# The first layer's routing inside its attention, and the third layer's loads and knots

## The edit

The router of the first layer becomes part of the attention's steps. Group g's four hidden chunks are made in steps 4g + 6 to 4g + 9, one in each, into the first half or the second of the scores' PSUM tile; its logits (rows are tokens now, with the bias by a product of its own) in step 4g + 9; the two choices in 4g + 10; the places, with a running sum over groups, in 4g + 11 and 4g + 12; its eight scatters in steps 4g + 13 to 4g + 15. After the attention VectorE finishes the two weights of each token. The loop of two steps is unrolled. The weights of the first four expert blocks are asked for in step 32.

In the third layer keys and hat count on one semaphore and the factors on another; the keys go onto the knots first and through the projection after that; the bias, put onto the knots once, is added by VectorE instead of a product on TensorE; and the second product of the next tile stands between the two halves of the key gather. The loads of keys come from rows instead of columns. Some other semaphores are merged, and the merged one of the first inputs counts the attention's weights and the context together.

```diff
-        def steps(eng, lag, step, ahead=0):
-
-            first = lag + 1
-            last = first + (NT - ahead - first) // 2 * 2
-            for u in range(first):
-                step(u, u % 2)
-            with eng.Fori(0, (last - first) // 2) as i:
-                u = i * 2 + first
-                step(u, first % 2)
-                step(u + 1, (first + 1) % 2)
-            for u in range(last, NT + lag):
+        def steps(step, last):
+
+            for u in range(last):
                 step(u, u % 2)
...
+        def router_hidden_pe(pe, u):
+            for first, lag in ((0, 6), (1, 7), (2, 8), (3, 9)):
+                g = group_at(u, lag)
+                if g is None:
+                    continue
+                if g == 0 and first == 0:
+                    pe.wait_ge(sem["w0_loaded"], 16)
+                pe.wait_ge(sem["xt_tile_ready"], (g + 1) * GT)
+                pe.wait_ge(sem["scores_centred"], min(u + 1, NT))
+                if 4 * g + first:
+                    pe.wait_ge(sem["hidden_relu_ready"], 4 * g + first)
+                pe.sem_inc(sem["pe_passed"], 1)
+                for c in (first,):
+                    pe.matmul(S0[:, 512 * (c % 2):512 * (c % 2) + 512],
+                              view(slab0, WF0, "rw1")[:, c * P:(c + 1) * P], xt_sb[:, g * GW:(g + 1) * GW],
+                              start=True, stop=True).then_inc(sem["hidden_full"], 1)
...
+        def router_logits_pe(pe, u):
+            g = group_at(u, 9)
+            if g is not None:
+                pe.wait_ge(sem["hidden_relu_ready"], 4 * g + 4)
+                if u >= NT + 2:
+                    pe.wait_ge(sem["xt_tile_ready"], NT)
+                if g:
+                    pe.wait_ge(sem["route_copied"], 2 * g)
+                pe.sem_inc(sem["pe_passed"], 1)
+                pe.matmul(ROUTER_LOGITS, const("ones")[0:1, :],
+                          rows_sb[0:1, ROWS["rb2"][0]:ROWS["rb2"][1]].unsqueeze(1).broadcast_to([1, GT, E]),
+                          start=True, stop=False)
+                for k in range(GT):
+                    for c in range(4):
+                        i = pe.matmul(ROUTER_LOGITS[:, k * E:(k + 1) * E], hid0[c][:, k * P:(k + 1) * P],
+                                      view(slab0, WF0, "rw2")[:, c * E:(c + 1) * E], start=False,
+                                      stop=k == GT - 1 and c == 3)
+                i.then_inc(sem["logits_t_full"], 1)
+            g = group_at(u, 11)
+            if g is not None:
+                pe.wait_ge(sem["mask_ready"], MASK0[0] + g + 1)
+                pe.wait_ge(sem["route_copied"], 2 * g + 1)
+                pe.sem_inc(sem["pe_passed"], 1)
+                pe.matmul(ROUTER_PLACES, const("before"), mask0, start=True, stop=False)
+                for k in range(1, GT):
+                    pe.matmul(ROUTER_PLACES[:, k * E:], const("ones"), mask0[:, 0:(GT - k) * E], start=False, stop=False)
+                pe.matmul(ROUTER_PLACES, const("ones"), sum0.unsqueeze(1).broadcast_to([P, GT, E]), start=False,
+                          stop=True).then_inc(sem["prefix_ready"], 1)
...
+        def router_hidden_act(act, u):
+            for first, lag in ((0, 6), (1, 7), (2, 8), (3, 9)):
+                g = group_at(u, lag)
+                if g is None:
+                    continue
+                if g:
+                    act.wait_ge(sem["logits_t_full"], g)
+                for c in (first,):
+                    act.wait_ge(sem["hidden_full"], 4 * g + c + 1)
+                    act.sem_inc(sem["act_passed"], 1)
+                    act.activation(hid0[c], S0[:, 512 * (c % 2):512 * (c % 2) + 512], ACT.Relu,
+                                   bias=col("rb1")[:, c:c + 1]).then_inc(sem["hidden_relu_ready"], 1)
...
+        def router_dve(dve, u):
+            if u == 0:
+                dve.memset(sum0, 0.0).then_inc(sem["carry_steps"], 1)
+            n = [0]
+
+            def link(ins):
+                ins.then_inc(sem["carry_steps"], 1)
+                n[0] += 1
+                dve.wait_ge(sem["carry_steps"], n[0])
...
+            def choose(values, k, here):
+                best, ranks = best0[:, k, here], ranks0[:, k, here]
+                w = wide0[:, 0:GT * E]
+                link(dve.tensor_reduce(best, tiles(values), AX.X, ALU.max))
+                link(dve.tensor_tensor(tiles(w), tiles(values), wide(best), ALU.is_ge))
+                link(dve.tensor_tensor(tiles(w), tiles(w), rank, ALU.mult))
+                link(dve.tensor_reduce(ranks, tiles(w), AX.X, ALU.max))
+                link(dve.tensor_tensor(tiles(picked0[k]), rank, wide(ranks), ALU.is_equal))
+
+            g = group_at(u, 10)
+            if g is not None:
+                here = slice(g * GT, (g + 1) * GT)
+                n[0] = 1 + STEPS0 * g
+                dve.wait_ge(sem["route_copied"], 2 * g + 1)
+                choose(logits0, 0, here)
+                link(dve.scalar_tensor_tensor(second0, picked0[0], -3.0e38, logits0, ALU.mult, ALU.add))
+                choose(second0, 1, here)
+                dve.tensor_tensor(mask0, picked0[0], picked0[1], ALU.add).then_inc(sem["mask_ready"], 1)
+            g = group_at(u, 12)
+            if g is not None:
+                here = slice(g * GT, (g + 1) * GT)
+                n[0] = 1 + STEPS0 * g + 11
+                dve.wait_ge(sem["route_copied"], 2 * g + 2)
+                for k in range(2):
+                    link(dve.tensor_tensor(wide0[:, k * GT * E:(k + 1) * GT * E], places0, picked0[k], ALU.mult))
+                eight = placed0[:, :, here]
+                index = index0.rearrange("p (k t) -> p k t", k=2)
+                spare = const("spare").rearrange("p (k t) -> p k t", k=2)[:, :, here]
+                link(dve.tensor_reduce(eight, wide0.rearrange("p (k t e) -> p k t e", k=2, e=E), AX.X, ALU.add))
+                link(dve.scalar_tensor_tensor(index, ranks0[:, :, here], -float(CAP0), eight, ALU.mult, ALU.add))
+                link(dve.tensor_tensor(index, index, spare, ALU.subtract))
+                link(dve.scalar_tensor_tensor(index, eight, float(CAP0), index, ALU.is_lt, ALU.mult))
+                link(dve.tensor_tensor(slot0_sb.rearrange("p (k t) -> p k t", k=2)[:, :, here], index,
+                                       const("spare_slot").rearrange("p (k t) -> p k t", k=2)[:, :, here], ALU.add))
+                link(dve.tensor_reduce(count0, mask0.rearrange("p (t e) -> p e t", e=E), AX.X, ALU.add))
+                link(dve.tensor_tensor(sum0, sum0, count0, ALU.add))
+                assert n[0] == 1 + STEPS0 * (g + 1)
...
+        def router_pool(pool, u):
+            for k in range(GT):
+                g = group_at(u, 13 + min(k, 2))
+                if g is None:
+                    continue
+                t = g * GT + k
+                if t == 0:
+                    pool.wait_ge(sem["slots_zeroed"], 16)
+                pool.wait_ge(sem["rows_kept"], t + 1)
+                pool.wait_ge(sem["carry_steps"], 1 + STEPS0 * (g + 1) - 2)
+                for c in range(2):
+                    pool.indirect_dma_start(slots_x, at_rows(slot0_sb[:, c * NT + t:c * NT + t + 1]),
+                                            xn_sb[:, t * D:(t + 1) * D], None).then_inc(sem["rows_scattered"], 16)
+            if u == NT:
+                for b in range(4):
+                    pool.dma_start(wblks[0][b], experts0[b * BW // CAP0 * P:(b * BW // CAP0 + 1) * P, :]).then_inc(
+                        sem[f"weights_gathered_{b}"], 16)
...
+                    if router_relus(u - 1):
+                        pe.wait_ge(sem["hidden_relu_ready"], router_relus(u - 1))
...
+                router_hidden_pe(pe, u)
...
+                router_logits_pe(pe, u)
+            steps(step, NT + 8)
...
+                router_dve(dve, u)
+            steps(step, NT + 9)
...
+                router_hidden_act(act, u)
...
+                router_copies_act(act, u)
...
+                router_pool(pool, u)
+            steps(step, NT + 12)
...
         def load_keys(queue, t, k):
-            queue.dma_start(keys_sb[k], ctx_pairs[:, bass.ds(t * P, P)]).then_inc(sem[f"hats_loaded_{k}"], 16)
+            queue.dma_start(keys_sb[k], ctx_pairs[bass.ds(t * P, P), :]).then_inc(sem[f"hats_loaded_{k}"], 16)
 
         def load_factors(queue, t, k):
             for half in range(2):
                 queue.dma_start(fac[k][32 * half:32 * half + 16, :],
                                 fac_d[bass.ds(t * 2, 2), half * (NSAMP // 2):(half + 1) * (NSAMP // 2)].rearrange(
-                                    "b (h k) q -> h b (k q)", k=NK)).then_inc(sem[f"hats_loaded_{k}"], 16)
+                                    "b (h k) q -> h b (k q)", k=NK)).then_inc(sem[f"excess_loaded_{k}"], 16)
...
         def a2_pe(pe):
-            def gather(u, kind):
-                for s in range(2):
+            def gather(u, kind, sides=(0, 1)):
+                for s in sides:
                     for hl in range(2):
```

(163 more changed lines are left out.)

126 lines of the change are left out of this document (42 added, 84 removed).

## What the kernel has to compute

```python
def L0_ffn(x, rw1, rb1, rw2, rb2, ew1, eb1, ew2, eb2):     # E = 8 experts, K = 2, CAP = 512
    logits = relu(x @ rw1 + rb1) @ rw2 + rb2               # router: 128 -> 512 -> 8
    vals, ids = top_k(logits, K)
    probs = softmax(vals)
    m = one_hot(ids.reshape(N * K), E)
    pos = cumsum(m, axis=0) - 1                            # place of a choice in its expert's queue
    keep = pos_tok < CAP
    disp = zeros(E, CAP, 128).at[ids_f, pos_c].add(xr * keep)
    h = relu(disp @ ew1 + eb1)
    eo = h @ ew2 + eb2
    y = eo[ids_f, pos_c] * (probs_f * keep)
...
def L2_xattn(k, v, q, mask, ...):                          # H = 16 heads, NK = 5 sampled keys each
    K = k @ Wk.T + bk;  V = v @ Wv.T + bv;  Qp = q @ Wq.T + bq
    off = Qp @ Woff.T + boff
    ix = place(off, mask)                                  # a real place among the keys
    i0 = floor(ix);  w1 = ix - i0;  w0 = 1 - w1
    sk = 0.5 * (w0 * gather(K, i0) + w1 * gather(K, i0 + 1))
    sv = 0.5 * (w0 * gather(V, i0) + w1 * gather(V, i0 + 1))
    attn = softmax(Qh . sk / sqrt(HD))
    return (attn . sv) @ Wo.T + bo
```

## Baseline

| what | before |
|---|---|
| median of 3 executions | 2511.26 us (2498.97 to 2511.62) |
| the profiled execution, its time | 2503.01 us |
| its span | 2501.2 us |
| TensorE busy | 1859.5 us (74%) |
| VectorE busy | 1288.2 us (52%) |
| ScalarE busy | 833.0 us (33%) |
| GpSimd busy | 998.3 us (40%) |
| first layer's attention, 100 to 420 us: busy TensorE, VectorE, ScalarE, GpSimd | 306.34, 218.00, 85.76, 143.19 of 320 us |
| third layer's attention, 1420 to 1680 us: the same | 244.07, 149.37, 190.01, 130.50 of 260 us |

### One profiled run, no edit

One profiled execution on the slowest core, in us unless ns is written; L12 is line 12 of the kernel. 1 busy time (PEld: TensorE's weight loads), 2 busy tenths in 40 slices (PEclk: granted clock), 3 DMA queues, 4 the chain that ended last, 5 costly groups with the idle time before them and its releaser, 6 DMA issues.

```text
span 2501.2 us, 47876 instructions
## 1 busy us (share of the span) xinstructions
PE 1859.5 (74%) x17198; PEld 1290.7 (52%) x17198; DVE 1288.2 (52%) x2963; ACT 833.0 (33%) x1428; POOL 998.3 (40%) x1630
## 2 busy tenths in 40 slices
PE   5999998810912888777955699995788857887691
PEld 4787887300901666545843243432455535666591
DVE  5666666030145566533479355552666657666211
ACT  2222222300401555421212577771122224444240
POOL 0444444036163557620241145453011146786324
PEclk9999999965955999889977799996899979889796
DMA  9600000011545000021723577761000000000372
GB/s 313 188 0 0 0 0 1 0 58 58 167 52 34 2 4 10 12 101 31 198 73 122 218 301 281 295 264 34 5 0 0 0 1 1 8 9 10 118 205 85
DMA packets 126579, 203.72 MB, mean 81 GB/s; under 512 B 24160, under 2 KB 107232, under 8 KB 121568
## 3 DMA queue, kind: packets, MB, share of 16 engines
q1 hardware_dynamic: 108880, 147.61, 17.0%
q0 software_dynamic: 17408, 53.84, 8.9%
q10 hardware_dynamic: 144, 0.34, 0.0%
HBM read 157.19 MB, written 44.56 MB: 81 GB/s over the span
## 4 chain that ended last, share of the span: by engine, by line
PE 38%; issue 19%; POOL 16%; DVE 15%; ACT 5%; DMA 5%; SPq 1%; POOLq 1%; DVEq 0%; ACTq 0%
PE ps L1928 4%; PE ps L1895 3%; PE ps L1908 2%; POOL slots_x L2097 2%; DMA arena<-fac_d 2%; PE ps L918 2%; ACT slab L1439 2%; POOL slab L2108 2%; POOL arena L1150 2%; PE ps L910 2%; PE ps L452 1%; PE ps L471 1%; PE ps L530 1%; PE ps L2230 1%; POOL slab L2113 1%
## 5 line engine op out<-in xcount | busy, mean ns | idle before, releaser
L396 PE MATMUL ps<-const_sb,xns_sb 128*128 128x128 f32 x160 | 39.4, 358 | 181.3 <-POOLq L2130 139.2
L1439 ACT ACTIVATE slab<-slab,const_sb 128x2560 f32<-128x2560 f32 x64 | 155.2, 2427 | 52.0 <-DMA arena<-fac_d 52.0
L1150 POOL TENSOR_TENSOR arena<-arena,rs_sb 128x1024 f32<-128x1024 f32 x64 | 121.6, 1899 | 112.4 <-DVE rs_sb L1098 97.4
L1354 PE MATMUL ps<-slab,arena 128*32 128x320 f32 x2048 | 159.8, 456 | 4.3 <-ACT slab L1439 4.2
L2283 ACT ACTIVATE arena<-ps 128x512 f32<-128x512 f32 (+1 forms) x104 | 62.1, 597 | 264.6 <-PE ps L2220 264.6
L2230 PEld LDWEIGHTS ps<-slab,arena 128*128 128x128 f32 (+1 forms) x832 | 105.5, 192 | 79.0 <-DVE arena L2320 44.5
L1974 ACT ACTIVATE arena<-ps,slab 128x256 f32<-128x256 f32 x160 | 67.2, 471 | 225.9 <-PE ps L1895 224.4
L2084 POOL DMA_INDIRECT slab<-in_experts,wrow_sb x48 | 45.1, 939 | 226.2 <-PE ps L1928 152.0
L918 PE MATMUL ps<-wsa_sb,const_sb 128*128 128x256 f32 x512 | 134.9, 409 | 0.0
L2230 PE MATMUL ps<-slab,arena 128*128 128x128 f32 (+1 forms) x832 | 110.2, 279 | 32.6 <-DVE arena L2320 32.6
L910 PE MATMUL ps<-const_sb,arena 128*128 128x128 f32 x512 | 78.1, 302 | 67.3 <-POOL arena L1150 66.7
(11 more groups left out here) (309 smaller groups left out, 4749.3 us busy)
## 6 DMA issues: line engine op xcount, KB each, us to landing
slab<-pos_d SPq DMA_DIRECT2D x32, 2560.0 KB
regions<-zeros_sb SPq DMA_DIRECT2D x1, 19456.0 KB, 71.5
slab<-in_experts POOLq DMA_DIRECT2D x16, 578.0 KB, 4.3
arena<-regions SPq DMA_DIRECT2D x48, 128.0 KB, 4.5
regions<-slab SPq DMA_DIRECT2D x48, 128.0 KB, 1.9
slots_x<-zeros_sb SPq DMA_DIRECT2D x1, 3072.0 KB, 27.3
slab<-in_wa SPq DMA_DIRECT2D x1, 2304.0 KB, 14.2
ctx_sb<-in_ctx_t SPq DMA_DIRECT2D x1, 2048.0 KB, 19.2
```

The lines of the kernel that those rows point to most:

```text
L1150: pool.tensor_tensor(e, e, rs_sb[:, (2 + t % 2) * H:(3 + t % 2) * H].unsqueeze(2).broadcast_to([P, H, S]), ALU.mult).then_inc(sem["probs_r ...
L1354: i = pe.matmul(GATHERED[2 * kind + s][32 * a:32 * a + 32, :], kvw[u % 2][:, at:at + 32], hat[u % 3][:, h * NK * S:(h + 1) * NK * S], star ...
L1439: act.activation(h, h, ACT.Abs, scale=PLACE_SCALE, bias=const("minus_key")).then_inc(sem["distances_ready"], 1)
```

## On the chip

Run time went down by 1.6%.

The changed kernel takes 2467.15 us (median of 4 runs, 2461.62 to 2474.04) against 2511.44 us of the kernel before: a ratio of 0.9841, 95% interval 0.9807 to 0.9875. It is faster, by 44 us, where the forecast had 89 us less; the time lies above the range of 2375 to 2458 us.

What follows compares the result with a forecast made beforehand. VectorE and TensorE waiting for each other bound the attention steps, TensorE the changed third layer. 172 to 35, plus 65, minus 17 gives 89 us less: from 2505 to 2416 us, range 2375 to 2458 at 8 in 10.

Steps and rivals of the forecast that it cites:

- Taking the routing out of the gap between attention and experts: First layer, last attention step to first expert block: 172 us shrinks to 35, removing about 137 us from the path.
- this tail: Behind the last attention step: four hidden chunks, logits, two short VectorE chains and some sixteen scatters remain, estimated at 35 us.
- What the attention pays: First layer's attention: router work lengthens its steps by about 9 to 10 us a group over seven groups, 65 us.
- given back: Attention steps: slack and the loop's branch, gone by unrolling, give some of the added time back; no size stated.
- hidden chunks: Attention: a hidden chunk of 0.9 us is added in each step of a group of four.
- logits and places: Attention: the router's logits and places add 3 us per group of four steps.
- VectorE's chains: Attention: twenty linked small VectorE operations at about 0.37 us add 7 us per group of four steps, an estimate.
- scatters: Attention: scatters on GpSimd add about 1 us per group of four steps.
- The third layer: Third layer's steps, 9.0 us long before: 0.5 us less a step, about 17 us with the stage's start.
- ScalarE no longer waiting for the factors: Third layer: ScalarE's first distance waits 2.28 us for the factors' load, which it does not read; this wait goes.
- a shorter step of TensorE: Third layer: the bias product, 0.69 us, leaves TensorE each step; TensorE is then the limit.
- The way to the other side: Attention: stalls and delayed probabilities grow 32 steps by over 5 us each, no third-layer gain, about 2528 us; slower 0.04.

## Review

### Why the direction was right and the size wrong

**Taking the routing out of the gap between attention and experts: right, with a tail that was sized too small.** Before, 172.8 us passed from the last tile's normalised rows (446.88 us) to the request for the first block's rows (619.71); after, 48.1 us (542.78 to 590.92). The forecast had 35 us for this tail: four hidden chunks, one run of logits, two short VectorE chains and some sixteen scatters. The tail has two runs of logits, the last group's and that of the group before, which the forecast did not count: ScalarE copies the last tile (L404) only behind the copy of those logits, and the last group's hidden chunks (L476) wait for that tile.

```profile
543.72 7.00 PE L498 MATMUL ps<-slab 128*128 128x8 f32 x32
...
550.85 0.27 ACT L404 ACTIVATE xt_sb<-ps 128x128 f32<-128x128 f32 x1
...
551.26 2.05 PE L476 MATMUL ps<-xt_sb,slab 128*128 128x512 f32 x2 [0.55 <-ACT xt_sb L404]
```

And TensorE ran at its lower clock from 542.78 us on: each run of logits took 7.0 us, where the first ones of the attention took 3.7 at the upper clock, and each of the four hidden chunks 2.05 us instead of 1.02. The run that was not counted (7.0 us) and the clock in the other one and in the chunks (3.3 and 4.1) come to 14.4 us, against the 13.1 that are missing; of the scatters, eight and not sixteen stand on the path at the end, so the other terms of the 35 us were not exact either. The clock of one stretch of the tail, from the windows of the kernel after (0.50 is in the column behind the busy times):

```profile
562.00:574.00 12.00, 8.90 (x36) 7.40 (x34) 1.53 (x9) 0.89 (x2) 6.72 (x7) 0.50 0.13 45
```

**What the attention pays: the step that failed.** The forecast said 9 to 10 us for a group of four steps, 65 us in all; measured are 12.8 us for each of the first two whole groups, 16 us for each of the three behind them, and 95.9 us in all. The later kind taken apart, by steps of the changed kernel and of the variants (the forecast's 5 us given back are what its terms leave to its 9 to 10):

| of a group of four steps | forecast, us | measured, us | from |
|---|---|---|---|
| hidden chunks | 3.6 | 4.0 | steps of 11.88 us without router, 12.87 with a chunk |
| logits and places | 3 | 4.9 | 17.10 (logits 96 columns wide) and 13.59 us, less 12.87 each |
| VectorE's chains | 7 | 4.5 | 14.83 and 15.44 us (a choices step at a clock of 1.00), less 12.87 each |
| scatters | 1 | 0 | the choices step takes 15.44 us ahead of the first scatter and 15.43 with two |
| TensorE at its lower clock | none | 4.1 | 19.64 less 17.10 and 17.04 less 15.44 |
| given back | about 5 | 1.6 | a step without router, put down to the unrolled loop: 12.28 to 11.88 us, four times |
| sum | 9 to 10 | 16.0 | |

Two steps of the reasoning were wrong. The forecast saw that VectorE and TensorE wait for each other, and still supposed that a good part of what was added would be taken up by slack. There was none where the chains were put: each link added its own length to the step (1.96 us for the nine small operations of the index, 2.57 us for the twelve of the choices). The 3.65 us of slack lay elsewhere in the same step, where VectorE waits for the head product. With the chains moved into that wait, and nothing else changed, the kernel took 2433.37 us in place of 2467.15 (ratios to the kernel before 0.9703 and 0.9841), and their two steps took 12.86 and 12.87 us, as if they were not there. The other thing missed was the clock: the forecast took its durations from stretches of the attention in which TensorE ran at 1.00. The narrow logits products sent it to the lower level in every group, and behind the idle time that the chain of choices made it fell in three of five. With products of 96 columns in place of 8, the logits steps went from 18.0 to 19.64 us, at a clock of 0.91 to 0.83, to 17.10 us at 1.00.

**The main cause of the measured outcome.** The routing moved into the attention shortens the path by 124.7 us behind it (172.8 less 48.1) and lengthens the attention by 95.9, which leaves 28.8 us; the third layer gives another 16, of which 14 are the factors' own semaphore. What kept the rest are VectorE's chains in a place without slack, and TensorE's clock: with the chains moved alone the first block's rows are asked for 29.6 us earlier than in the change, with the logits 96 columns wide alone 11.2 us earlier. With both mended the first block's rows are asked for 73.6 us earlier than in the kernel before, not 28.8, and the kernel takes 2418.02 us (ratio 0.9667), close to the forecast of 2416. That it is so close is luck: its attention grew by 54.3 us and not by 65 (the last tile's rows at 501.21 us), its tail took 44.9 us and not 35, and the two errors cancel.

**The third layer: right in amount, and in part in reason.** Forecast were 17 us, from ScalarE no longer waiting for the factors and a shorter step of TensorE, which was to be the limit then, 0.5 us a step; the stage gave 16.4. With the factors counted on the hat's semaphore again, and the rest left as changed, 14.2 us of that are lost. Its place was only half foreseen: the first output of the stage comes 10.1 us earlier against the first block's rows (799.5 us behind them instead of 809.6), and from the first to the last output it is 283.3 us instead of 289.4. So most of the gain lies at the start: ScalarE's first distance begins 766.1 us behind those rows, 775.5 before, and 775.4 with the factors counted on the hat's semaphore again. The steps gave 0.2 us each instead of 0.5, so that the amount is right is partly luck. TensorE alone is not their limit: 33.1 us of ScalarE's idle time now end with the load of the hat.

**The way to the other side did not come.** It asked that each step grow by over 5 us and that scatters delay the probabilities. The steps grew by 3.0 us on average (95.9 us over 32) and by 4 in the later groups, and the scatters cost nothing that a step shows.

### What to carry to other kernels

Before work is put into a pipelined step, follow the ring of waits in it: an engine that idles at one point can have no slack at another, and the same instructions can cost their full length or nothing, by which wait they stand at. When products are put into a busy stage, look at how wide they are and at what the stage's clock does behind them, and not only at their own duration. And price the pieces that are left at the end at the clock that they will have there: it was 0.50 in the tail here, where TensorE was busy for 27.8 of 48.1 us.

### What the runs showed of the hardware

- A run of 32 passes of 8 columns, with no idle time in it by the profile, was followed by TensorE's lower clock (0.51 over 6 us, the scores at 1.99 us instead of 1.16). All six logits steps of the changed kernel lost clock in this way (0.83 or 0.91 over the step); with 96 columns a pass none of six did (1.00, scores at 1.16 us).
- The width cost next to nothing: 3.81 us for 32 passes of 96 columns (119 ns each); 3.74 us for 32 of 8 columns in the first groups, and 4.14 us in later ones, where the clock was already lower in part of the run (0.89). The Trainium skill, page "TensorE: Matmul & The Clock Gate", section "LDWEIGHTS (loading the stationary operand)", makes the load of the stationary operand depend on its own columns alone; its formula gives 107 ns for 128 columns, as an estimate, and the trace agrees with a load that sets the pace: the 32 loads take 3.65 us at either width, 114 ns each, and fill nearly all of the run.
- The fall was not the same in all groups: each of the first two logits steps of the changed kernel took about 18.1 us (0.91), the later ones 19.64 (0.83); the first two choices steps took 15.4 us (1.00), the three behind them 16.9 to 17.1 (0.90), with the same 2.46 to 2.47 us of idle time. Why it was deeper in some steps, and absent in others, was not tried.
